# Two 3x3 convolutions with batch norm: w2 behind x, and one more nested chunk with statistics on ScalarE in eight of 32 images

### Which function is being tuned?

```python
def _quant_ste(x, bits):
    n = float(2 ** (bits - 1) - 1)
    s = jnp.max(jnp.abs(x)) + 1e-12
    xq = jnp.round(x / s * n) / n * s
    return x + jax.lax.stop_gradient(xq - x)

def _qconv(x, w):            # 3x3, stride 1, padding 1, 8-bit x and w
    return conv(_quant_ste(x, 8), _quant_ste(w, 8))

def _bn(x, gamma, beta):     # mean and variance over images, rows and columns
    return (x - mean) * rsqrt(var + 1e-5) * gamma + beta

out = relu(_bn(_qconv(x, w1), gamma1, beta1))
out = _bn(_qconv(out, w2), gamma2, beta2)
out = relu(out + x)
```

### Which lines change?

The whole of w2 is loaded on the queue of x, behind x, and each core's own 16 columns are the first of it, so the separate load of them is gone. VectorE takes w2's range by partition before the first image is combined; it goes through DRAM to all partitions and is reduced there, and the rounding follows in single steps in images 8 to 14. In images 1, 5, ... 29 the second chunk (c = 1) is nested too. In the same images ScalarE measures the first chunk in two passes, sum and sum of squares, in place of VectorE's two statistics instructions; GpSimd turns the sums into sets in image 30, and VectorE merges them there.

```diff
-NESTED = [(p, c) for p in range(1, B) for c in (0, 2) if (p, c) != (B - 1, 2)]
+ONE_BY_ACT = range(1, B - 1, 4)
+NESTED = [(p, c) for p in range(1, B) for c in (0, 1, 2) if (p, c) != (B - 1, 2) and (c != 1 or p in ONE_BY_ACT)]
 BY_ACT = (0, 1)
-COUNTED = B * CH - len(BY_ACT)
+COUNTED = B * CH - len(BY_ACT) - len(ONE_BY_ACT)
+COUNTED_HERE = ((B - 1) * CH - len(ONE_BY_ACT)) * HW // CH
...
+W2_STEPS = 8
...
-                    sp.wait_ge(w_ready, 1 + BH)
+                    sp.wait_ge(w_ready, 1)
...
+            sp.dma_start(w2_raw, w2.rearrange("p t o -> p (t o)")).then_inc(w_loaded[1], 16)
+            sp.wait_ge(w2_part_ready, 1)
+            sp.dma_start(w2_parts.rearrange("(p n) -> p n", n=1), w_part[:, 1:2]).then_inc(w2_part_stored, 16)
+            sp.wait_ge(w2_part_stored, 16)
+            sp.dma_start(w2_parts_of_all, w2_parts.rearrange("(n p) -> n p", n=1).broadcast_to([P, P])).then_inc(w2_parts_loaded, 16)
...
+                if p in ONE_BY_ACT:
+                    sp.wait_ge(one_measured, 2 * by_act_to(p))
...
+            sp.wait_ge(w_ready, 1 + BH)
...
-                    if (p + 1, c - 1) in NESTED:
-                        add_cols_odd(p + 1, c - 1)
+                    for quarter in (c - 1, c):
+                        if (p + 1, quarter) in NESTED:
+                            add_cols_odd(p + 1, quarter)
+                if (p, c) == (B - 2, 0):
+                    pool.wait_ge(one_measured, 2 * len(ONE_BY_ACT))
+                    nc.gpsimd.tensor_tensor(act_powers, act_sets[:, :, 1], act_sets[:, :, 1], ALU.mult).then_inc(powers_ready, 1)
+                    nc.gpsimd.memset(act_sets[:, :, 0:1], float(2 * CN)).then_inc(count_set, 1)
+                    pool.wait_ge(powers_ready, 1)
+                    nc.gpsimd.tensor_scalar(act_powers, act_powers, -1.0 / (2 * CN), None, ALU.mult).then_inc(powers_ready, 1)
+                    pool.wait_ge(pivot_ready, 1)
+                    nc.gpsimd.tensor_scalar(act_sets[:, :, 1], act_sets[:, :, 1], 1.0 / (2 * CN), triples[:, 0, 1:2],
+                                            ALU.mult, ALU.add).then_inc(act_sets_ready, 1)
+                    pool.wait_ge(powers_ready, 2)
+                    nc.gpsimd.tensor_tensor(act_sets[:, :, 2], act_powers, act_sets[:, :, 2], ALU.add).then_inc(act_sets_ready, 1)
...
-            act.dma_start(w2_raw, w2.rearrange("p t o -> p (t o)")).then_inc(w_loaded[1], 16)
-            act.dma_start(w_own, w2_own).then_inc(w_loaded[2], 16)
...
-            act.wait_ge(w_loaded[2], 16)
-            act.wait_ge(w_rate, 2)
-            nc.scalar.activation(w_own, w_own, ACT.Identity, bias=v("magic"),
-                                 scale=w_steps[:, 1:2]).then_inc(w_scaled, 1)
...
+            def measure_one(p, n):
+
+                k = by_act_to(p) - 1
+                act.wait_ge(combined, p * CH + 1)
+                act.wait_ge(own_done, p * CH + 2)
+                act.wait_ge(pivot_ready, 1)
+                if 2 * k + n > 0:
+                    act.wait_ge(one_measured, 2 * k + n)
+                used_rows = q[:, p % 2, 1:PAIRS - 1, :].rearrange("p h (k c) -> p (h k) c", k=2)
+                unread = used_rows.rearrange("p (x j) c -> p x j c", x=4)[:, :, 0:2 * CP - 1:2, 0:W2]
+                nc.scalar.activation(unread, y1_chunk(p * CH).rearrange("p x (j c) -> p x j c", c=W2),
+                                     (ACT.Identity, ACT.Square)[n], bias=v("minus_pivot"),
+                                     accum_out=act_sets[:, k, 1 + n:2 + n]).then_inc(one_measured, 1)
...
+                    elif p in ONE_BY_ACT:
+                        measure_one(p, c - 2)
+                    elif (p, c) == (W2_STEPS + 4, 2):
+                        act.wait_ge(w_rate, 2)
+                        nc.scalar.activation(w_own, w_own, ACT.Identity, bias=v("magic"),
+                                             scale=w_steps[:, 1:2]).then_inc(w_scaled, 1)
...
-            w_range_of(1, w2_raw)
-            w_rate_of(1)
-            dve.wait_ge(w_scaled, 2)
-            dve.wait_ge(cleared, 2)
-            for k in range(BH):
-                round_w2(k)
+            def w2_step(n):
+
+                dve.wait_ge(step, links[0])
+                if n == 0:
+                    dve.wait_ge(w2_parts_loaded, 16)
+                    link_later(nc.vector.tensor_reduce(w_range[:, 1:2], w2_parts_of_all, AX.X, ALU.max))
+                elif n == 1:
+                    link_later(w_steps_of(1)[0]())
+                elif n == 2:
+                    link_later(w_steps_of(1)[1]())
+                elif n == 3:
+                    w_steps_of(1)[2]()
+                else:
+                    dve.wait_ge(w_scaled, 2)
+                    dve.wait_ge(cleared, 2)
+                    round_w2(n - 5)
...
+            def aggregate_by_act():
+
+                dve.wait_ge(aggregated, B - 2)
+                dve.wait_ge(act_sets_ready, 2)
+                dve.wait_ge(count_set, 1)
+                nc.vector.memset(others_by_act[:, 0:1], float(len(ONE_BY_ACT) * 2 * CN))
+                link_later(nc.vector.tensor_tensor(triples[:, 0:B - 2, 2], triples[:, 0:B - 2, 2], triples[:, 0:B - 2, 0],
+                                                   ALU.mult))
+                link(nc.vector.bn_aggr(others_by_act[:, 1:3], act_sets.rearrange("p b s -> p (b s)")))
+                link_later(nc.vector.tensor_scalar(others_by_act[:, 2:3], others_by_act[:, 2:3],
+                                                   float(len(ONE_BY_ACT) * 2 * CN), None, ALU.mult))
 
             def aggregate(p):
-                dve.wait_ge(counted, (p + 1) * CH)
+                dve.wait_ge(counted, (p + 1) * CH - by_act_to(p))
+                own_sets = stats[:, p % 2, 2:] if p in ONE_BY_ACT else stats[:, p % 2]
                 nc.vector.bn_aggr(triples[:, p, 1:3],
-                                  stats[:, p % 2].rearrange("p c s -> p (c s)")).then_inc(aggregated, 1)
+                                  own_sets.rearrange("p c s -> p (c s)")).then_inc(aggregated, 1)
+                if p == 0:
+                    dve.wait_ge(aggregated, 1)
+                    nc.vector.tensor_scalar(v("minus_pivot"), triples[:, 0, 1:2], -1.0, None, ALU.mult).then_inc(pivot_ready, 1)
...
+            w_range_of(1, w2_raw)
             for g in range(B * CH):
                 p, c = divmod(g, CH)
                 combine(g)
                 if g >= B * CH - CH + len(BY_ACT):
                     count(g)
-                elif 0 < g <= B * CH - CH:
+                elif 0 < g <= B * CH - CH and not (c == 1 and p in ONE_BY_ACT):
                     count(g - 1)
                 if c == 1 and p > 0:
                     aggregate(p - 1)
                     if p == B - 1:
                         aggregate_others()
+                if (p, c) == (B - 2, 2):
+                    aggregate_by_act()
                 if c % 2 == 1 and p + 1 < B:
                     add_half(p + 1, c // 2)
 
+                if c == 0 and p in range(W2_STEPS, W2_STEPS + 7) and p != W2_STEPS + 4:
+                    w2_step(p - W2_STEPS)
```

More of the change, by code:

```diff
@@ L120, in build_program @@
     w2 = given("w2", (P, 9, P))
-    w2_own = given("w2_own", (P, 9, OC))
     gamma1_rows = given("gamma1_rows", (P, P))
@@ L127, in build_program @@
     diagonal = given("diagonal", (P, P))
+    w2_parts = nc.dram_tensor("w2_parts", (P,), F32, kind="Internal").ap()
     out = nc.dram_tensor("out", (B // 2, P, 2 * N2), F32, kind="ExternalOutput").ap().rearrange("m p n -> p m n")
@@ L156, in build_program @@
         KEPT = used[0]
-        sets = small(2 * CH * 2 * 6 + B - TAILS + TAILS * TAIL)
+        sets = small(2 * CH * 2 * 6 + 6 + 3 * len(BY_ACT) + 4 * len(ONE_BY_ACT))
         stats = sets[:, 0:2 * CH * 2 * 6].rearrange("p (m c s) -> p m c s", m=2, s=6)
-        x_max = sets[:, 2 * CH * 2 * 6:]
-        others = sets[:, 2 * CH * 2 * 6:2 * CH * 2 * 6 + 3]
+        x_max = sets[:, 2 * CH * 2 * 6:2 * CH * 2 * 6 + B - TAILS + TAILS * TAIL]
+        others, others_by_act = (sets[:, 2 * CH * 2 * 6 + 3 * k:2 * CH * 2 * 6 + 3 * k + 3] for k in range(2))
         LAST = (CH + len(BY_ACT)) * 2 * 6 - 3 * len(BY_ACT)
-        last_sets = sets[:, LAST:2 * CH * 2 * 6 + 3]
-        free = 2 * CH * 2 * 6 + 3
+        last_sets = sets[:, LAST:2 * CH * 2 * 6 + 6]
+        free = 2 * CH * 2 * 6 + 6
         sums = sets[:, free:free + 2 * len(BY_ACT)]
         squares = sets[:, free + 2 * len(BY_ACT):free + 3 * len(BY_ACT)]
+        free += 3 * len(BY_ACT)
+        act_sets = sets[:, free:free + 3 * len(ONE_BY_ACT)].rearrange("p (b s) -> p b s", s=3)
+        act_powers = sets[:, free + 3 * len(ONE_BY_ACT):free + 4 * len(ONE_BY_ACT)]
         UNUSED = used[0]
@@ L174, in build_program @@
         w2_raw = ring[:, SLOTS, UNUSED:UNUSED + 9 * P]
-        w_own = early[:, 16 * P:16 * P + 9 * OC].rearrange("p (t o) -> p t o", t=9)
+        w_own = w2_raw.rearrange("p (t o) -> p t o", t=9)[:, :, 0:OC]
```

(64 more changed lines are left out.)

### Where does the old version spend its time?

One profiled execution on the slowest core, in us unless ns is written; L12 is line 12 of the kernel. 1 busy time (PEld: TensorE's weight loads), 2 busy tenths in 40 slices (PEclk: granted clock), 3 DMA queues, 4 the chain that ended last, 5 costly groups with the idle time before them and its releaser, 6 DMA issues.

```text
span 594.9 us, 10888 instructions; the slowest of 8 cores (590.3 to 594.9 us)
## 1 busy us (share of the span) xinstructions
PE 397.7 (67%) x4314; PEld 304.8 (51%) x4314; DVE 508.2 (85%) x836; ACT 277.3 (47%) x382; POOL 281.4 (47%) x268
## 2 busy tenths in 40 slices
PE   0000000000499999999999999999999987888810
PEld 0000000000258778878778878778888656655510
DVE  1199997767879999999999999999999976687584
ACT  0000000000036675766657566675756476676655
POOL 4000000000048999999999999999999600000000
PEclk9999999999999999999999999999999999899965
DMA  8999999999903999999999993000000289999998
GB/s 238 319 331 327 343 340 333 334 334 330 312 9 150 262 318 340 318 328 327 317 321 322 326 312 136 1 2 1 1 2 2 44 262 319 339 338 339 332 361 307
DMA packets 18482, 148.34 MB, mean 249 GB/s; under 512 B 2176, under 2 KB 3712, under 8 KB 8064
## 3 DMA queue, kind: packets, MB, share of 16 engines
q1 hardware_dynamic: 17568, 146.26, 74.6%
q10 hardware_dynamic: 864, 1.39, 0.9%
HBM read 113.92 MB, written 33.72 MB: 248 GB/s over the span
## 4 chain that ended last, share of the span: by engine, by line
PE 64%; DMA 21%; DVE 8%; issue 3%; ACT 2%; POOL 0%; another core or an unknown queue 0%; ACTq 0%; DVEq 0%
PE psum L524 22%; DMA ring<-x 16%; PE psum L476 15%; PE psum L558 12%; PE psum L474 8%; DMA ring<-gamma_rows 4%; PE psum L506 4%; DVE ring L711 3%; ACT ring L649 2%; PE psum L512 2%; PE psum L456 2%; DVE ring L748 1%; DVE taps_and_x L917 1%; DVE q L777 0%; DVE ring L785 0%
## 5 line engine op out<-in xcount | busy, mean ns | idle before, releaser
L415 POOL TENSOR_TENSOR ring<-ring 128x392 f32<-128x392 f32 (+1 forms) x128 | 183.5, 1434 | 28.3 <-ACT ring L618 24.9
L591 ACT ACTIVATE q<-ring,numbers 128x1680 uint16<-128x1680 f32 (+1 forms) x62 | 106.4, 1717 | 123.3 <-DVE numbers L754 123.3
L524 PE MATMUL psum<-q,taps_and_x 128*128 128x196 f16 x1512 | 153.6, 249 | 0.1
L396 POOL TENSOR_TENSOR ring<-q 128x420 f16<-128x420 f16 (+1 forms) x65 | 59.9, 921 | 164.1 <-DVE q L777 164.1
L524 PEld LDWEIGHTS psum<-q,taps_and_x 128*128 128x128 f16 x1512 | 132.9, 96 | 0.3 <-DVE by_image L785 0.3
L792 DVE BATCH_NORM_STATS2 ring<-ring 128x6 f32<-128x392 f32 x252 | 129.2, 552 | 0.1
L785 DVE CUSTOM_DVE_ANT_1 ring<-psum,ring 128x784 f32<-128x784 f32 x128 | 122.4, 956 | 2.6 <-POOL ring L415 2.5
L711 DVE TENSOR_REDUCE ring<-ring 128x1 f32<-128x3136 f32 x29 | 97.9, 3416 | 18.8 <-DMA ring<-x 18.8
L613 ACT COPY ring<-psum 128x392 f32<-128x392 f32 x128 | 62.2, 486 | 102.5 <-PE psum L476 99.2
L456 PE MATMUL psum<-w_t 128*128 128x384 f16 x92 | 19.2, 353 | 113.7 <-DVE ring L748 113.2
L476 PE MATMUL psum<-u,taps_and_x 128*128 128x392 f16 x256 | 85.3, 333 | 0.2 <-DVE u L766 0.2
(11 more groups left out here) (105 smaller groups left out, 309.8 us busy)
## 6 DMA issues: line engine op xcount, KB each, us to landing
ring<-x SPq DMA_DIRECT2D x46, 1568.0 KB, 37.0
y_spill<-ring SPq DMA_DIRECT2D x17, 1568.0 KB, 14.7
ring<-y_spill SPq DMA_DIRECT2D x15, 1568.0 KB, 24.2
ring<-x SPq DMA_DIRECT2D x12, 392.0 KB, 25.3
ring<-x_own SPq DMA_DIRECT2D x3, 1568.0 KB, 37.8
out<-ring SPq DMA_DIRECT2D x12, 392.0 KB, 5.2
ring<-y_spill SPq DMA_DIRECT2D x2, 784.0 KB, 8.5
ring<-w ACTq DMA_DIRECT2D x2, 576.0 KB, 21.4
```

What stands on the lines that cost most here:

```text
L415: nc.gpsimd.tensor_tensor(here[:, 0:2 * rows].rearrange("p (r k) n -> p r k n", k=2), here[:, 2:4].rearrange("p (r k) n -> p r k n", r=1). ...
L524: mm = pe.matmul(bank, w1_t[:, ODD_ROW * row + 5 * k + weight, :], rows(c, row + 2 * k)[:, :, AT_COL[at_col]:AT_COL[at_col] + W2], start=( ...
L591: nc.scalar.activation(pixels(p, lo, hi), pixels_in(p, lo, hi), ACT.Identity, bias=v("raised"), scale=v("x_steps")).then_inc(q_ready, 1)
```

### How long did it take before?

| | |
|---|---|
| time, median of 3 runs | 592.34 us (592.3 to 592.82) |
| profiled execution, its own time | 596.64 us |
| its span, slowest core (eight cores) | 594.9 us (590.3 to 594.9) |
| VectorE, TensorE, GpSimd, ScalarE busy in the span | 85%, 67%, 47%, 47% |
| first convolution, 250 to 330 us: VectorE, TensorE busy | 80.00 and 80.00 of 80 us |
| the same: GpSimd, ScalarE busy | 73.50 and 52.72 us |
| range of x, 20 to 150 us: DMA engines busy, rate | 100%, 333 GB/s |
| loads of w2 ahead of the end of x | 576 KB and 72 KB |

### Did it help?

New time over old: 1.017, so slower.

The changed kernel takes 602.44 us (median of 5 runs, 601.82 to 603.52) against 592.5 us; the ratio is 1.017, 95% interval 1.0156 to 1.0184, so it is slower by about 10 us. The direction was forecast; the amount was put at 6.7 us.

A forecast was written before the change was run, and what follows sets the result against it. The prediction took VectorE to bound the first convolution, with GpSimd hardly slower. From 592.3 us it added 7.7 for waits, took off 2.0 for the front and added 1.0 for merging and w2 steps: 599.0 us, 8 in 10 between 589.5 and 602.5.

The forecast's parts named there:

- the limit: First convolution: VectorE's instructions follow one another without a gap, about 9.4 us an image, so VectorE was taken to bound it.
- the term for GpSimd's chain: Images 1 to 29 with a nested second chunk: VectorE waits about 1.03 us each, half in image 1, 7.7 us lost.
- the detour of w2's range: Before the first combination: the prediction gave no time to a store and load through DRAM.
- the saved time falls into this wait: Eight images: the 8.8 us of statistics taken off VectorE are lost in its waiting for GpSimd before the third chunk.
- lead of 0.36 us: Third chunk: GpSimd's sum ends at 272.85, VectorE's combination starts at 273.21; set against 1.39 us of added GpSimd work.
- The merging of ScalarE's sets in image 30 and the single steps on w2: First convolution: the merging and six w2 steps land on a saturated VectorE, for about 1 us, an estimate.
- The range of w2 fits into VectorE's wait before the first combination: Before the first image is combined: taking w2's range was claimed to fit into VectorE's idle time, with no term in the sum.
- The front: Before x has landed: 664 kB less are read, at 333 GB/s 2.0 us won.

### Why was the prediction right in its direction and wrong in its amount?

The kernel got slower by 10 us for two main reasons, and each was measured by itself. The second chunks nested in eight images, which give GpSimd more to add up ahead of the third chunk, and the statistics moved to ScalarE cost 6.1 us: with w2 left as it was, the kernel took 598.79 against 592.73 us. The move of w2 cost 3.0 us by itself, 595.73 against 592.73 us: w2's range goes through DRAM, by a store of 128 values of 4 bytes on each core and a load behind it, and TensorE stopped in image 1. With the store and the load left out the changed kernel took 597.76 in place of 602.44 us. Three steps of the prediction failed: the limit, the size of the term for GpSimd's chain, and the detour of w2's range, which it put at nothing. Point by point:

- **"VectorE is the limit of the first convolution": wrong.** TensorE is. VectorE had no gap between 250 and 330 us, and this was read as a limit; but TensorE was busy 80.00 of 80 us as well, and the chain of waits from 268 to 278 us named TensorE's products alone. With 8.8 us of statistics taken off VectorE and nothing else changed, the kernel took 594.05 against 592.73 us, and the images stayed at 9.41 us. The time went into VectorE's adds of two float16 rows, 69.4 us in all in place of 61.1 us; one lasted 1.78 us in place of 0.84 us. Where such an add starts while GpSimd runs a sum, it ends about 0.45 us after that sum, and the wait counts as busy.
- **"GpSimd's longer chain ahead of the third chunk makes VectorE wait, and the saved time falls into this wait": right.** In image 5 VectorE waits 1.85 us for GpSimd's sum, the interval between the second and the third combination grows from 2.86 to 3.55 us, and TensorE waits 0.49 us behind it. With the nested chunk alone, and VectorE counting every chunk again, the kernel still took 596.25 against 592.53 us.
- **The size of that term, 7.7 us: too large.** It was 1.39 us more on GpSimd less a lead of 0.36 us before the third chunk, 1.03 us for each nested chunk. For one nested chunk alone the image before it takes 0.35 us more and its own 0.52 us more, together 0.87 us; but the next two are 0.31 and 0.16 us shorter, as the combinations catch up with TensorE, which has no gap there. Four images come to 38.06 against 37.66 us, 0.4 us more, and that is TensorE's one wait of 0.40 us in them. The whole first convolution grew by 3.6 us (301.1 to 301.3 against 297.6 us), half of the term. The lead of 0.36 us was also no slack: before the change too the float16 add waited there for GpSimd's sum to end.
- **The merging of ScalarE's sets in image 30 and the single steps on w2, about 1 us: too small.** With the statistics alone moved, image 30 takes 10.77 in place of 9.41 us, 1.36 us more. The steps on w2 in images 8 to 14 cost nothing: with only w2 moved these images take 9.40 to 9.44 us. With nested chunks and statistics together the first convolution is 303.75 us long, 6.2 us more than before, while the two parts alone add 3.6 and 1.35 us. Of the 1.2 us between, about 0.5 lie in image 30, which the nested chunks alone had brought down to 8.94 us, and most of the rest in TensorE's wait in each four images, 0.50 in place of 0.40 us; why it grew was not tested.
- **Missed: the detour of w2's range through DRAM.** "The range of w2 fits into VectorE's wait before the first combination" holds for VectorE's own reduction, 1.35 us, but the store and the load behind it were put at nothing, without a reason. They cost 4.7 us. The load could be issued 7.9 us after the store on one core and 15.8 us after it on another, and while the eight cores' stores and loads were under way TensorE stopped for up to 4.6 us. On six cores of the changed kernel the granted clock fell to 1.2 GHz for a while around the stop's end. With the load kept and the store left out image 1 took 10.07 us, with both 15.3 us.
- **The front, 2.0 us won by reading less ahead of x: right in kind, 1.4 us in size.** Averaged over the cores, the step by which x is rounded, which waits for all of x, is known at 162.5 to 163.1 us in the four kernels that load w2 behind x, and at 164.0 to 164.3 us in the three that load it ahead of x.

The sum as measured: 6.1 us for nesting and statistics and 3.0 us for w2 make 9.1 of the 9.9 us. That the forecast of 6.7 us came as near as it did is in part luck, as its errors partly cancelled: about 4 us too much for the chain, against 1.6 us too little for the merging and for what nesting and statistics cost only together, 0.6 us too much won at the front, and 4.7 us missing for the detour. The direction doesn't hang on this: without the detour the kernel is slower too, 597.76 against 592.73 us.

The stop is tied to the store by these runs. With the store left out, and a load of another row of the same size in the place of the one behind it, there is none. With it, every stop of over 1 us ended within 1.3 us of the time at which the later store in its pair of cores (0 and 1, 2 and 3 and so on) let the load behind it be issued. How a store of 512 bytes holds TensorE is not settled, nor whether the 4-byte pieces or the eight cores' storing at once matter; no run varied either. The packets of 16 KB that the profile calls instruction, on a DMA queue of their own, support one reading, that TensorE's instructions came late. From the one ahead of image 1 to the next they are 14 to 16 us apart in the kernels without the store. In the two kernels with it they are 21.5 to 26.6 us apart on 13 of 16 cores, and 16.8 to 17.7 us on the other three, where the longest stop was 0.4 to 1.1 us. But one core with 23.3 us shows a stop of 0.4 us only, and on core 6 of the changed kernel the late packet is recorded after TensorE had gone on.

The Trainium skill, "DMA: Bandwidth & Descriptors", section "Specifications", says that transfers under 512 bytes are done by reading, modifying and writing back. No run here shows that. Section "Back-pressure in remote DMA" of the same page of the Trainium skill says of transfers between cores that stalled writes hold up the other queues of the same DMA engine. The late instruction packets would fit that, though the store here goes to DRAM. With w2 alone moved, core 7 recorded no packet of any queue for 15 us while its store was outstanding; as it had issued no other transfer, this doesn't show that one was held up.

For VectorE's hidden wait the Trainium skill, "SBUF — State Buffer", sections "SBUF: two separate sides" and "Who interferes with whom", says that a VectorE instruction with two SBUF inputs contends with a GpSimd instruction that reads SBUF, and that the one that starts later waits until the other has ended. The traces agree: the add takes 0.53 us when it starts ahead of GpSimd's sum, and 1.78 us when it starts 0.5 us behind its beginning.

### What carries over to other kernels?

An engine that shows no gap need not be the limit: where two are at 100% of a stage, read the chain of waits in that stage, and see whether one of the busy engine's instructions changes its length from image to image. Work added to an engine that is ahead cost here only what its chain added to the limiting engine's waits, less what the images behind it won back, 0.4 us over four images for 1.39 us of sums; so size it over a whole period. Price a transfer of a few hundred bytes in 4-byte pieces by the time until it completes, 6 to 16 us here, and by what stands still meanwhile.

### What did the hardware show that was not expected?

- A store of 128 pieces of 4 bytes, made by eight cores at about the same time on otherwise idle DMA queues, let the load that waits for it be issued after 6.0 to 7.9 us on one core of each pair (0 and 1, 2 and 3, 4 and 5, 6 and 7) and after 13.8 to 15.8 us on the other; without that store a load of 64 KB in 512-byte pieces was through within 2.5 to 4.6 us, and TensorE didn't stop.
- After a stop of 3.5 us TensorE came back at 1.2 in place of 2.4 GHz: eight products took 1.51 us in place of 0.86 us, and the granted clock averaged 0.78 over image 1.
- A VectorE add of two float16 operands lasted 0.51 to 1.92 us in the changed kernel by what GpSimd was doing, and the whole of it counts as busy.
